# Loading one more node tile ahead of the last window sums of three edge walks, and gathering six tiles in the last step

### What is the reference?

```python
def gat_layer(x, W, a_l, a_r, b, src, dst, num_nodes):   # twice: 2 heads, then 1
    z = (x @ W).reshape(num_nodes, heads, d)
    e = leaky(el[src] + er[dst])
    ex = jnp.exp(e - segment_max(e, dst)[dst])
    alpha = ex / segment_sum(ex, dst)[dst]
    return segment_sum(z[src] * alpha[:, :, None], dst) + b
...
agg = segment_sum(x[src] * w[:, None], dst)              # the mean layer
agg = agg / jnp.maximum(segment_sum(w, dst), 1e-06)[:, None]
y = x + gelu(agg @ W1 + b1) @ W2 + b2
```

### What does the change do?

Unit 49 (tile 46) is loaded once 96 of the 98 windows are stored, and only the units behind it wait for all 98. In the attention walks its load also stands ahead of unit 48's store on the queue. The plan tests one node tile more (47 in place of 46) for the flag, and its table is some entries longer. GpSimd's loops run `rest` times, with the last eight steps written out; the very last gathers six tiles, and TensorE waits for six there. The two tiles that aren't gathered hold padding alone; their one-hot products still run, on the rows of an earlier step.

```diff
+LAST_TILES = GROUP_TILES - (EP - E) // TILE
-LEAST_TAIL = LEAD
-UNITS = LONG_LOOPS * UNROLL // 2 + 1 + NODE_TILES
+LATE_PAIRS = -(-NODE_TILES // 2)
+UNITS = LONG_LOOPS * UNROLL // 2 + 2 + 2 * LATE_PAIRS
...
-        checked = NODE_TILES - LEAD
+        checked = NODE_TILES - LEAD + 1
...
-            dve.tensor_scalar(tail[:, 0:1], tail[:, 0:1], float(NODE_TILES - LEAST_TAIL), float(LEAST_TAIL), ALU.mult, ALU.add)
-            dve.drain()
-            dve.tensor_scalar(tail[:, 1:2], tail[:, 0:1], 0.5, -0.5, ALU.mult, ALU.add)
+            dve.tensor_scalar(tail[:, 1:2], tail[:, 0:1], float(LATE_PAIRS - 1), 1.0, ALU.mult, ALU.add)
...
             if node:                                    # SyncE, walks 1 and 2
-                node.store(sp, n * PAIRS, 0, row_of(sp, n * PAIRS))
                 left = pairs_left(sp)
                 u = n * PAIRS + 1
-                node.load(sp, u, 1, row_of(sp, u), stored, n * (16 * UNROLL) + 48)
+                node.load(sp, u, 1, row_of(sp, u), stored, n * (16 * UNROLL) + 16)
+                node.store(sp, n * PAIRS, 0, row_of(sp, n * PAIRS))
+                sp.wait_ge(stored, n * (16 * UNROLL) + 48)
+                sp.sem_inc(sp_tick, 1)
...
-            def gather(s, k):                           # GpSimd, all three walks
+            def gather(s, k, tiles=GROUP_TILES):
-                for t in range(GROUP_TILES):
+                for t in range(tiles):
-            with pool.Fori(0, n) as i:
+            with pool.Fori(0, rest) as i:
                 for j in range(UNROLL):
                     gather(i * UNROLL + (j + 2), (j + 2) % UNROLL)
+            for j in range(UNROLL):
+                gather(rest * UNROLL + (j + 2), (j + 2) % UNROLL, LAST_TILES if j == UNROLL - 1 else GROUP_TILES)
...
-                    pe.wait_ge(gathered[2 * b + j], turn * (16 * GROUP_TILES))
+                    missing = 16 * (GROUP_TILES - LAST_TILES) if last and j else 0
+                    pe.wait_ge(gathered[2 * b + j], turn * (16 * GROUP_TILES) - missing)
...
-            sp.wait_ge(stored, n * (16 * UNROLL) + 48)  # SyncE, walk 3
-            sp.sem_inc(sp_tick, 1)
-            all_nodes_left(sp, rest, nodes)
+            def first(base, half, c, on):
+                sp.wait_ge(stored, n * (16 * UNROLL) + 16)
+                sp.sem_inc(sp_tick, 1)
+                nodes(base, half, c, on)
+                sp.wait_ge(stored, n * (16 * UNROLL) + 48)
+                sp.sem_inc(sp_tick, 1)
+            all_nodes_left(sp, rest, nodes, first)
...
-                pe.wait_ge(gathered[2 * m + 1], turn * (16 * GROUP_TILES) + 16 * GROUP_TILES)
+                pe.wait_ge(gathered[2 * m + 1], turn * (16 * GROUP_TILES) + 16 * (GROUP_TILES if ahead else LAST_TILES))
```

More of the change, by code:

```diff
@@ L47 @@
 NODE_ROWS = UNITS_END * TILE
-LEAST_TAIL = LEAD
-UNITS = LONG_LOOPS * UNROLL // 2 + 1 + NODE_TILES
+LATE_PAIRS = -(-NODE_TILES // 2)
+UNITS = LONG_LOOPS * UNROLL // 2 + 2 + 2 * LATE_PAIRS
 MAX_UNITS = UNITS + UNITS % 2
-assert LEAST_TAIL % 2 == 1 and NODE_TILES % 2 == 1
+assert LEAD == 3 and NODE_TILES % 2 == 1
 assert NODE_TILES * TILE == NP and NODE_ROWS >= NA and 2 * NODE_TILES == GROUPS
@@ L316, in resets @@
             dve.tensor_scalar(begin[:, :], nit[:, :], float(UNROLL // 2 * TILE),
-                              float((LOOPS * UNROLL // 2 + 1 - LEAD) * TILE), ALU.mult, ALU.add)
+                              float((LOOPS * UNROLL // 2 + 2 - LEAD) * TILE), ALU.mult, ALU.add)
             dve.drain()
-            dve.tensor_scalar(tailf[:, :], tailf[:, :], begin[:, 0:1], float((NODE_TILES - 1) * TILE), ALU.subtract, ALU.min)
+            dve.tensor_scalar(tailf[:, :], tailf[:, :], begin[:, 0:1], float(NODE_TILES * TILE), ALU.subtract, ALU.min)
             dve.drain()
@@ L759, in pairs_left @@
         def pairs_left(eng):
-            return eng.value_load(keep["tail"][0:1, 1:2], min_val=LEAST_TAIL // 2, max_val=NODE_TILES // 2)
+            return eng.value_load(keep["tail"][0:1, 1:2], min_val=1, max_val=LATE_PAIRS)
         def turns(eng):
@@ L827, in gather @@
                         in_offset=bass.IndirectOffsetOnAxis(ap=idx[k][:, t:t + 1], axis=0)).then_inc(gathered[k], 16)
-            n = turns(pool)
+            rest = rest_of(pool)
             gather(0, 0)
             gather(1, 1)
-            with pool.Fori(0, n) as i:
+            with pool.Fori(0, rest) as i:
                 for j in range(UNROLL):
                     gather(i * UNROLL + (j + 2), (j + 2) % UNROLL)
+            for j in range(UNROLL):
+                gather(rest * UNROLL + (j + 2), (j + 2) % UNROLL, LAST_TILES if j == UNROLL - 1 else GROUP_TILES)
         @block.scalar
@@ L922, in _, with turn_el @@
                 node.start_pe(pe)
-            def turn_el(p, b, turn):
+            def turn_el(p, b, turn, last=False):
                 for j in range(2):
-                    pe.wait_ge(gathered[2 * b + j], turn * (16 * GROUP_TILES))
+                    missing = 16 * (GROUP_TILES - LAST_TILES) if last and j else 0
+                    pe.wait_ge(gathered[2 * b + j], turn * (16 * GROUP_TILES) - missing)
                 el = Z[b][:, :, :].rearrange("p t (h w) -> p (t h) w", w=HS)[:, :, HW]
@@ L969, in _, with pair @@
             n, rest = turns(pe), rest_of(pe)
-            def pair(p, m, s, turn):
+            def pair(p, m, s, turn, last=False):
                 b = (m + 2) % PAIRS
@@ L975, in pair @@
                 if turn is not None:
-                    turn_el(p + 2, b, turn)
+                    turn_el(p + 2, b, turn, last)
                 products(s, 2 * m, 1)
@@ L1003, in _ @@
                 more = m + 2 <= PAIRS
-                pair(rest * PAIRS + m, m, rest * UNROLL + 2 * m, rest + (1 + (m + 2) // PAIRS) if more else None)
+                pair(rest * PAIRS + m, m, rest * UNROLL + 2 * m, rest + (1 + (m + 2) // PAIRS) if more else None, m + 2 == PAIRS)
             pair(n * PAIRS, 0, n * UNROLL, None)
@@ L1879, in all_pairs, with all_nodes_left @@
             return n, rest
-        def all_nodes_left(eng, rest, nodes):
+        def all_nodes_left(eng, rest, nodes, first=None):
             left = pairs_left(eng)
-            nodes(rest * PAIRS, rest * (PAIRS // 2), PAIRS + 1, ALL)
+            (first or nodes)(rest * PAIRS, rest * (PAIRS // 2), PAIRS + 1, ALL)
             with eng.Fori(0, left) as i:
@@ L1942, in _, with gather @@
         def _(pool):
-            def gather(s, k):
+            def gather(s, k, tiles=GROUP_TILES):
                 pool.wait_ge(done8, s + 1)
@@ L1950, in gather @@
                         in_offset=bass.IndirectOffsetOnAxis(ap=idx[k][:, t:t + 1], axis=0)).then_inc(gathered[k], 16)
-            n, _ = turns(pool)
+            _, rest = turns(pool)
             gather(0, 0)
             gather(1, 1)
-            with pool.Fori(0, n) as i:
+            with pool.Fori(0, rest) as i:
                 for j in range(UNROLL):
                     gather(i * UNROLL + (j + 2), (j + 2) % UNROLL)
+            for j in range(UNROLL):
+                gather(rest * UNROLL + (j + 2), (j + 2) % UNROLL, LAST_TILES if j == UNROLL - 1 else GROUP_TILES)
         @block.scalar
```

### What did one profiled run look like?

How to read it: one execution, slowest core, us unless ns; L and a number is a source line. 1 busy time by engine, 2 the same in 40 slices (tenths; PEclk the granted TensorE clock), 3 DMA queues, 4 the chain that set the end, 5 groups by cost and what they waited for, 6 DMA issues and landing times. The chain is left out here.

```text
span 4328.2 us, 61954 instructions
## 1 busy us (share of the span) xinstructions
PE 2867.8 (66%) x11931; PEld 1803.2 (42%) x11931; DVE 2041.5 (47%) x6184; ACT 1639.8 (38%) x5013; POOL 2668.1 (62%) x2678
## 2 busy tenths in 40 slices
PE   5166666666635666667663999916666667664999
PEld 4133333333313333333333887703434434332666
DVE  5477777777625556556656122152223232223222
ACT  3133343343324444444440333214455554542323
POOL 1477777777557777777741666627777777761121
PEclk9588888888857777777776999957888888886999
DMA  6545445444345555555531788755555555551111
GB/s 204 174 125 129 128 126 128 128 126 126 94 120 140 138 137 139 140 137 136 141 97 48 198 215 219 193 160 142 146 144 150 144 146 147 145 133 64 53 54 52
DMA packets 347496, 580.41 MB, mean 134 GB/s; under 512 B 71180, under 2 KB 245102, under 8 KB 346030
## 3 DMA queue, kind: packets, MB, share of 16 engines
q0 software_dynamic: 141600, 367.79, 34.6%
q1 hardware_dynamic: 175870, 178.01, 13.3%
q10 hardware_dynamic: 29808, 32.66, 2.4%
HBM read 474.81 MB, written 103.40 MB: 134 GB/s over the span
## 5 line engine op out<-in xcount | busy, mean ns | idle before, releaser
L825 POOL DMA_INDIRECT walk_rows<-z_one_head,walk_idx x784 | 764.7, 975 | 309.2 <-issue 231.3
L825 POOL DMA_INDIRECT walk_rows<-z_two_heads,walk_idx x784 | 766.4, 977 | 280.9 <-issue 226.5
L1948 POOL DMA_INDIRECT walk_rows<-h,walk_idx x784 | 745.6, 951 | 259.0 <-issue 236.8
L2093 PE MATMUL walk_ps_part<-walk_rows,walk_whot 128*80 128x257 f32 x1568 | 505.5, 461 | 321.1 <-DMA walk_rows<-h,walk_idx 283.1
L965 PE MATMUL walk_ps_part<-walk_rows,walk_whot 128*80 128x257 f32 x1568 | 545.3, 483 | 0.0
L928 PE MATMUL walk_ps_row_scores<-keep_ident,walk_rows 128*32 128x128 f32 (+1 forms) x98 | 35.4, 361 | 752.1 <-DMA walk_rows<-z_two_heads,walk_idx 408.4
L965 PE MATMUL walk_ps_part<-walk_rows,walk_hot 128*80 128x258 f32 x1568 | 485.4, 438 | 0.0
L2093 PEld LDWEIGHTS walk_ps_part<-walk_rows,walk_whot 128*80 128x80 f32 x1568 | 261.4, 182 | 497.8 <-issue 460.6
L928 PEld LDWEIGHTS walk_ps_row_scores<-keep_ident,walk_rows 128*32 128x32 f32 (+1 forms) x98 | 9.8, 100 | 792.7 <-issue 792.7
L965 PEld LDWEIGHTS walk_ps_part<-walk_rows,walk_whot 128*80 128x80 f32 x1568 | 264.8, 187 | 136.8 <-issue 99.3
L965 PEld LDWEIGHTS walk_ps_part<-walk_rows,walk_hot 128*80 128x80 f32 x1568 | 239.6, 170 | 112.2 <-issue 62.4
(11 more groups left out here) (381 smaller groups left out, 5124.8 us busy)
## 6 DMA issues: line engine op xcount, KB each, us to landing
exp_w<-in_ffn_W SPq DMA_DIRECT2D x108, 512.0 KB
agg<-walk_window ACTq DMA_DIRECT2D x198, 80.3 KB
walk_n_agg<-agg SPq DMA_DIRECT2D x104, 128.5 KB, 2.8
x<-walk_n_x SPq DMA_DIRECT2D x104, 128.0 KB, 3.2
h<-walk_n_h SPq DMA_DIRECT2D x104, 128.0 KB, 2.7
walk_rows<-z_two_heads,walk_idx POOLq DMA_INDIRECT x784, 2.8
walk_rows<-z_one_head,walk_idx POOLq DMA_INDIRECT x784, 2.9
walk_rows<-h,walk_idx POOLq DMA_INDIRECT x784, 2.8
```

The lines of the kernel that those rows point to most:

```text
L825: pool.indirect_dma_start(out=Z[k // 2][:, k % 2 * GROUP_TILES + t, :], out_offset=None, in_=table, in_offset=bass.IndirectOffsetOnAxis(ap ...
L1948: pool.indirect_dma_start(out=Z[k // 2][:, k % 2 * GROUP_TILES + t, :], out_offset=None, in_=table, in_offset=bass.IndirectOffsetOnAxis(ap ...
L2093: last = pe.matmul(P[k % 2][0:WIN, 0:HW], S[k % HOTS][:, t, :], Z[k // 2][:, k % 2 * GROUP_TILES + t, :], start=t == 0, stop=t == GROUP_TI ...
```

### What were the times without the change?

| | |
|---|---|
| time, median of 3 runs | 4333.63 us |
| profiled execution, its own time | 4329.91 us |
| span of the profiled execution | 4328.2 us |
| mean granted TensorE clock | 0.817 |
| TensorE matmul / GpSimd busy | 2867.8 us / 2668.1 us |
| VectorE / ScalarE busy | 2041.5 us / 1639.8 us |
| gathers, each walk | 784 |
| first and last gather issued, walk 1 | 148.1 us, 1152.1 us |
| first and last gather issued, walk 2 | 1223.6 us, 2226.0 us |
| first and last gather issued, walk 3 | 2895.0 us, 3878.2 us |

### Did it help?

The edit hardly moved the run time (-0.34%).

| | before | after |
|---|---|---|
| median, 20 executions each, on several chips | 4335.05 us | 4325.95 us |
| lowest, highest | 4326.76, 4350.00 us | 4309.01, 4335.13 us |
| profiled execution, span | 4328.2 us | 4319.1 us |
| gathers, each walk | 784 | 782 |

The ratio of after to before is 0.9966, interval 0.9955 to 0.9977: of 4335 us, 14.7 us less (10.0 to 19.5). Two executions of one program lie up to 26 us apart, so single profiles are read here by stretches, not by their spans.

The account below looks back on a forecast made before the run. The change was taken to act only at the three walks' ends, where two chains run in series. Gathers 5.0 + 0.7 us and unit 49's load 14.3 us sum to 20 us: 4314 us, from 4304 to 4325 us.

Parts of the forecast that it names:

- early load: At the three walks' ends: unit 49 is ready when ScalarE has copied the last window, saving 14.3 us in all.
- two gathers fewer: Last gathers of each walk: 2.5 us off the chain in walks 1 and 2 each, 0.7 us in walk 3.
- pace of walk 1: Walk 1 before its end: no time counted, since the change was said to act only at the walks' ends.
- Unit 50: Behind unit 49 at the walks' ends: its load keeps its moment, data land just in time; tail's shift could be partly eaten.
- The strongest way to slower: GpSimd's 62 written-out gathers a walk, fetched afresh, lose 0.2 us each: 37 us, 4351 us; slower by over 0.3%: chance 0.04.
- The flag: Stays clear because the last targets lie far beyond tile 46, so no walk gets a long tail; no time counted.

### Why was the prediction right, and where its sum was too large?

The forecast was 4314 us, 20 us under the 4333.6 us known then, and faster with a chance of 0.8. Measured were 14.7 us less (10.0 to 19.5), so the direction and the mechanism were right and the sum was some 5 us too large. The stretches at the walks' ends gave nearly the whole 20 us; what they gave was partly lost again in walk 1, where the sum had no term. The medians say less than the ratio: 4335.05 us before and 4325.95 us after, and in a second timing on one chip 4336.71 and 4324.94 us.

| | forecast | read from the profiles |
|---|---|---|
| early load, walks 1, 2 and mean walk | 4.4 + 5.5 + 4.4 us | 5.6 + 5.2 + 3.0 us |
| two gathers fewer, walks 1, 2 and mean walk | 2.5 + 2.5 + 0.7 us | 3.3 us, nothing that shows, about 2 us |
| pace of walk 1 | no term | about 7 us slower |

**The main cause is the earlier load of one node tile.** Before, ScalarE stood idle 4.46, 5.60 and 4.44 us in the three walks behind the last window's copy, for a tile that was loaded only once that window was stored. With the load 8 us ahead of the store it stands idle 0.38, 0.49 and 1.16 us. From the last window's store to the next stage walk 1 takes 20.9 us in place of 26.5, walk 2 22.2 in place of 27.4, and the mean walk with the network behind it 428.7 in place of 431.7: 13.8 us, where I had summed 14.3. The attention walks' stretches are short in all nine profiles with the earlier load in them, and at their old length in all five without it. In walk 1 some 1.4 of the 5.6 us are luck with the clock: the last node tile's products took 1.67 us at a granted clock of 1.00 in place of 3.03 us at 0.50. With the load earlier but all eight gathers kept they ran at 0.50, and walk 1 gained 3.7 to 4.1 us. The mean walk gave 3.0 us of my 4.4; TensorE waits there for VectorE, which has the norms of older tiles in front of the new one. (With the load earlier and all gathers left in their loop it gave 4.2 and 4.5 us; where that difference comes from wasn't followed.)

**Unit 50 didn't give it back.** Unit 50 is the tile behind the one that is loaded earlier, and I had said that its load lands just in time. In walk 1 TensorE waited 1.37 us for it, and it followed the tile before it after 5.9 us in place of 4.5. The tile behind it then followed in 4.8 us in place of 6.3, so the last tile began 12.4 us behind the last window's store in place of 16.6 us.

**The step that failed is a term put at nothing: the pace of walk 1.** I had the change act only at the walks' ends. Up to its last step walk 1 took 995.2 to 998.1 us in the three profiles of kernels with the old plan, the table of node tiles and the flag that the device works out first (two of the kernel before, one with nothing but the written-out gathers). In the ten profiles of kernels with the change's plan it took 1002.5 to 1006.7 us, but for one of 996.1 us, which is the first of the change. The means are 7 us apart. With these 7 us taken off what each kernel's stretches save, an estimate from single profiles, these timings come out inside their intervals: the change 12 us (measured 14.7), the earlier load alone 6.5 (3.5, then 6.9), the earlier load in walks 1 and 2 only 2 (3.0), all but the saved gathers 5 (9.5), and the saved gathers alone 1.7 us slower (1.7 us slower, ratio 1.0004). The kernel that gathers only two tiles in the last step doesn't: 12 us at most by its stretches, measured 21.7 (14.7 to 29.0). The slower walk is also why the halves of the change don't add up to the whole: both have it.

**Of the gathers' term the sum held, but not its split.** I took it from one profile of before that a long wait on the gathers before the last pair's scores means that the walk hangs on them. In walk 1 that holds: TensorE still waits 5.54 us for the last gather, and from the first gather of the last step to the last window's store it takes 50.6 us in place of 53.9. In walk 2 the other chain (scores, weights, one-hots, node tile) stands close behind: a second profile of the unchanged kernel has 0.17 us of that wait in place of 10.27 us. The same stretch takes 55.8 to 61.9 us there with eight gathers and 55.6 to 62.0 us with six, so nothing shows in a swing of 6 us. In the mean walk it takes 18.3 to 19.8 us with eight and 16.0 to 17.3 us with six, some 2 us where I had counted 0.7. With only two gathers in the last step walk 1 gained 0.9 us of the 5.0 us more that they save, and walk 2 took 63.0 us, so below six gathers the other chain is the longer. That the whole term comes to 5.3 us where I had 5.7 us is luck.

**What the runs didn't settle.** No kernel had the new plan alone. So it isn't shown that the plan slows walk 1; the profiles show only that nine of ten with it have the slower walk and none of three without it. Where the time goes is shown: into gathers that wait for a product of VectorE (last section), 23.0, 25.8 and 23.4 us of walk 1 in the three, 23.9 us in the change's first profile and 30.2 to 34.4 us in the other nine. The second profile of the same changed program has 31.8 us, so the pace also differs between executions of one program. The kernel before, timed against itself, was off by 0.0012 (from 0.9995 to 1.0029).

**The strongest way to slower didn't come.** I feared 0.2 us for each of the 62 written-out gathers. Writing the turn out alone took 1.0003 of the time (0.9991 to 1.0015), and the gathers stayed 1.25 us apart. The flag that would have put all node tiles behind the walk stayed clear, as I had said: no walk got a long tail.

### What carries over to other kernels?

Where a pipeline's last items wait for the last stores of what feeds them, load each item as soon as its own inputs are stored; the gain is close to the idle time of the first engine behind the feeder, and it can be read from one row. A wait on the slower chain, seen in one profile, doesn't mean that shortening this chain pays: look at that wait over the whole loop and in a second profile, and where it swings between 10 us and nothing, a second chain is as long. Time a program against itself before reading halves of a change that move the whole by 0.1%. When a part of a change is put back, look at what stays behind in every variant (here the plan), since adding the halves counts it twice.

### What did the runs show of the hardware?

A gather's issue on GpSimd takes 0.95 us, but up to 1.51 us in walk 1 of the kernel before, and the 1.25 us from gather to gather pace the walk. Three cases in the timeline of the kernel before:

```profile
1141.28 0.83 DVE L1041 TENSOR_TENSOR walk_picked<-walk_hot,walk_er_all 128x640 f32<-128x640 f32 x1
1141.67 1.27 POOL L825 DMA_INDIRECT walk_rows<-z_two_heads,walk_idx  x1 [0.30 <-issue]
...
1142.18 0.82 DVE L1043 TENSOR_REDUCE walk_er<-walk_picked 128x8 f32<-128x640 f32 x1
...
1145.43 0.82 DVE L1043 TENSOR_REDUCE walk_er<-walk_picked 128x8 f32<-128x640 f32 x1
1145.75 0.95 POOL L825 DMA_INDIRECT walk_rows<-z_two_heads,walk_idx  x1 [0.31 <-issue]
...
1146.42 0.83 DVE L1041 TENSOR_TENSOR walk_picked<-walk_hot,walk_er_all 128x640 f32<-128x640 f32 x1 [0.17 <-issue]
...
1147.01 1.05 POOL L825 DMA_INDIRECT walk_rows<-z_two_heads,walk_idx  x1 [0.30 <-issue]
```

The first gather starts while VectorE multiplies two operands from SBUF (1141.28 to 1142.11 us) and ends at 1142.94, 0.83 us behind that operation. The second starts while a sum runs and before the next such product, and takes 0.95 us. The third starts within it (until 1147.25) and ends at 1148.06, 0.81 us behind it. Of the 100 gathers over 1.0 us in walk 1 of this profile 99 start while such a product runs, and each of them ends 0.82 to 0.83 us behind its end (the rows above are rounded); the hundredth does the same behind a product of a node tile. The profile of the early load alone shows 115 of 116. Of the 183 gathers that overlap a product but started before it, none is over 1.0 us. So the gather waits out the product if the product started first. A gather that started first isn't held up, but it doesn't hold the product up either: those 183 products start as early as 0.02 us into a gather, and none takes over 0.84 us. The sum that follows (`TENSOR_REDUCE`, 0.82 us) holds none up: 92 gathers start while one runs, the second case among them, and none is over 1.0 us. I had blamed the sums in an expectation; the products were shortened with them in that experiment. In walks 2 and 3 of this profile 92 of the 93 gathers over 1.0 us end in the same way 0.82 to 0.83 us behind a `TENSOR_TENSOR`, `TENSOR_SCALAR` or `SCALAR_TENSOR_TENSOR` of VectorE.

The Trainium skill, page "SBUF — State Buffer", section "Who interferes with whom", says that a VectorE instruction with two SBUF inputs contends with a GpSimd instruction that reads SBUF, that the order of issue decides which of them blocks, and that `tensor_reduce` doesn't contend. The trace agrees, with the 99 gathers above, where the product came first; where the gather came first it shows no block of the product. The same section infers that descriptor generation isn't held up by `tensor_tensor`; for these indirect gathers, which read their indices from SBUF, the measurement shows otherwise.

These waits cost 23 us of walk 1 in the profile of before and 32 us in that of the early load alone (the sum of what the long gathers took beyond 0.946 us), which is the difference of the two paces. With products and sums cut to one tile of eight the walk gathered in 982.1 us and the kernel took 4295.19 us in its one execution, 49 us under the median of the kernel before timed beside it (4344.56 us), over three times what the change brought.
